# Layer norms with centred transposes, and an inverse transform on half of its rows

**Profiler page.** The page is one execution under the profiler, slowest core; times in us unless marked ns, Lnnn a source line. Parts: engine busy times, 40 slices in busy tenths (PEclk is TensorE's granted clock), DMA queues, the critical chain, the costliest instruction groups (busy, mean ns, idle before and its releaser), DMA issues. The chain is left out here.

```text
span 584.2 us, 7567 instructions; the slowest of 8 cores (573.9 to 584.2 us)
## 1 busy us (share of the span) xinstructions
PE 493.9 (85%) x2737; PEld 365.7 (63%) x2737; DVE 303.6 (52%) x802; ACT 191.0 (33%) x417; POOL 52.6 (9%) x43
## 2 busy tenths in 40 slices
PE   3999989999999775989994869988998995677964
PEld 1697877687986341487972457758997763264521
DVE  3798799646734525323140844403410454873756
ACT  4313002212021112441130643312240137872685
POOL 6202140000000000630000030000000000200011
PEclk9999989999999886966698859999997996866566
DMA  8600004330734421599107002467956720000002
GB/s 250 220 1 1 0 1 116 99 104 4 210 106 130 136 53 47 151 297 337 49 7 159 2 0 108 163 185 169 261 203 141 137 55 1 1 2 0 2 0 83
DMA packets 36168, 58.31 MB, mean 100 GB/s; under 512 B 2196, under 2 KB 31044, under 8 KB 35204
## 3 DMA queue, kind: packets, MB, share of 16 engines
q1 hardware_dynamic: 28196, 47.51, 28.4%
q10 hardware_dynamic: 7936, 10.32, 6.8%
HBM read 35.57 MB, written 22.25 MB: 99 GB/s over the span
## 5 line engine op out<-in xcount | busy, mean ns | idle before, releaser
L497 PE MATMUL psum<-stream_high,wconv_high 128*98 128x392 f32 (+1 forms) x248 | 81.2, 327 | 0.0
L497 PE MATMUL psum<-stream_low,wconv_high 128*98 128x392 f32 (+1 forms) x248 | 80.1, 323 | 0.0
L497 PE MATMUL psum<-stream_high,wconv_low 128*98 128x392 f32 (+1 forms) x248 | 80.0, 323 | 0.0
L145 PE MATMUL psum<-small_consts 128*128 128x320 f32 x122 | 40.3, 484 | 10.0 <-DMA small_consts<-small_in 10.0
L1344 ACT ACTIVATE xt<-psum,shift,rstd 112x96 f32<-112x96 f32 x112 | 39.2, 435 | 21.1 <-DVE shift L1371 21.0
L538 PE MATMUL psum<-band,vt 112*32 112x336 f32 (+6 forms) x312 | 40.5, 647 | 6.5 <-DMA band<-image 6.5
L497 PEld LDWEIGHTS psum<-stream_high,wconv_high 128*98 128x98 f32 x248 | 41.6, 168 | 5.8 <-issue 2.1
L497 PEld LDWEIGHTS psum<-stream_high,wconv_low 128*98 128x98 f32 x248 | 41.5, 167 | 4.0
L497 PEld LDWEIGHTS psum<-stream_low,wconv_high 128*98 128x98 f32 x248 | 41.7, 168 | 3.8
L145 PEld LDWEIGHTS psum<-small_consts 128*128 128x128 f32 x122 | 25.0, 212 | 21.3 <-DMA small_consts<-small_in 10.0
L538 PEld LDWEIGHTS psum<-band,vt 112*32 112x32 f32 x312 | 21.9, 132 | 24.6 <-issue 21.1
(11 more groups left out here) (254 smaller groups left out, 885.5 us busy)
## 6 DMA issues: line engine op xcount, KB each, us to landing
band<-image SPq DMA_DIRECT2D x30, 224.0 KB, 3.8
image<-prob SPq DMA_DIRECT2D x12, 392.0 KB, 4.3
turn<-rowf SPq DMA_DIRECT2D x6, 768.0 KB, 3.4
turn<-rowf ACTq DMA_DIRECT2D x6, 768.0 KB, 6.5
colin<-turn SPq DMA_DIRECT2D x12, 336.0 KB
colin<-turn ACTq DMA_DIRECT2D x12, 336.0 KB
m<-m_in SPq DMA_DIRECT2D x1, 3584.0 KB, 17.9
ma<-ma_in SPq DMA_DIRECT2D x1, 3584.0 KB, 27.5
```

What stands on the lines that cost most here:

```text
L145: nc.tensor.matmul(out[:, 0:WARM_COLS], s.k["ident"][:, :], s.small_consts[:, 0:WARM_COLS], start=True, stop=True)
L497: last = nc.tensor.matmul(ps(key)[0:2 * TAPS, 0:2 * pairs * QV], wconv[w][:, first:first + 2 * TAPS], rows if pairs == QC else rows[:, :, ...
```

**Starting point.**

- median of 3 runs: 586.88 us (586.4 to 587.25)
- profiled execution, its own time: 585.96 us
- span of the core shown: 584.2 us
- TensorE (PE) busy: 493.9 us, 85%
- VectorE (DVE) busy: 303.6 us, 52%
- ScalarE (ACT) busy: 191.0 us, 33%
- moved by DMA: 58.31 MB, mean 100 GB/s

**Task.**

```python
def _ln_t(v, eps=1e-5):
    m = jnp.mean(v, axis=-1, keepdims=True)
    s = jnp.var(v, axis=-1, keepdims=True)
    return (v - m) / jnp.sqrt(s + eps)
...
    h = jax.nn.relu(_bn(jnp.einsum('bnc,hc->bnh', x, w1), ...))
    X = jnp.fft.fft(h, axis=1, norm='ortho')
    xr = jax.nn.relu(X.real * rd - X.imag * idg + rb)
    xi = jax.nn.relu(X.imag * rd + X.real * idg + ib)
    y = jnp.fft.ifft(xr + 1j * xi, axis=1, norm='ortho').real.astype(jnp.float32)
    o = jnp.einsum('bnh,ch->bnc', y, w2)
...
t = t + _L2_attn_ref(_ln_t(t), ...)
t = t + _L2_ffn_ref(_ln_t(t), ...)
t = t + _L3_attn_ref(_ln_t(t), ...)
t = t + _L3_ffn_ref(_ln_t(t), ...)
```

**Modification.** In the norm, the four transposes of a chunk become four products with a constant matrix, the identity minus 1/96, so that the turned chunk has its mean taken off already. ScalarE squares the 384 columns at once, VectorE sums them per token, ScalarE takes the root of the mean of squares, and VectorE takes the reciprocal and multiplies the whole chunk by it with a broadcast. In the inverse transform, each frequency is joined with the conjugate of its mirror after the rectification, so that 29 of the 56 rows are enough; `inv1`, its stores and the second turn's loads have 29 rows (32 with padding), and `inv2` does two tokens' rows in one product of 112 columns. The forward transform keeps all 56 rows, in another order. Layer 1 writes its normed chunk in the order in which it lies in the target.

```diff
+KH = W // 2 + 1
+KHP = 32
+SPECTRA = [[0, W // 2, 1, 2, W - 1, W - 2, 3, W - 3]]
+SPECTRA += [[4 * n, 4 * n + 1, W - 4 * n, W - 4 * n - 1, 4 * n + 2, 4 * n + 3, W - 4 * n - 2, W - 4 * n - 3]
+            for n in range(1, NC2)]
+HALVES = [[f for f in chunk if f < KH] for chunk in SPECTRA]
+KEPT = [len(chunk) for chunk in HALVES]
+FIRST = [sum(KEPT[:n]) for n in range(NC2)]
...
         x_done(pe, c)
         take(pe, ("turned", c))
         for i in range(4):
-            last = nc.tensor.transpose(ps(("turned", c))[0:PR, i * C:(i + 1) * C],
-                                       x[:, c * CH + i * PR:c * CH + (i + 1) * PR], s.k["ident"][0:C, 0:C])
+            last = nc.tensor.matmul(ps(("turned", c))[0:PR, i * C:(i + 1) * C],
+                                    x[:, c * CH + i * PR:c * CH + (i + 1) * PR], s.k["center"][:, :],
+                                    start=True, stop=True)
         last.then_inc(filled(("turned", c)), 1)
...
 def norm_scalar(nc, s, act, full, ps, emptied, out, shaped=lambda src: src, **to_out):
     def turn(c):
 
-        act.wait_ge(s.moments_ready, c + 1)
-        nc.scalar.activation(s.std[:, 4 * c:4 * c + 4], s.moments[:, 4 * c:4 * c + 4, 1], ACT.Sqrt,
-                             bias=s.k["eps"][0:PR, :]).then_inc(s.std_ready, 1)
+        full(act, ("turned", c))
+        if c >= 2:
+            act.wait_ge(s.sums_ready, c - 1)
+        nc.scalar.activation(s.squares[c % 2][:, :], ps(("turned", c))[0:PR, 0:4 * C],
+                             ACT.Square).then_inc(s.squares_ready, 1)
 
     def scale(c):
-        act.wait_ge(s.rstd_ready, c + 1)
-        for t in range(4 * c, 4 * c + 4):
-            last = nc.scalar.activation(s.xt[:, t, 0:C], ps(("turned", c))[0:PR, (t % 4) * C:(t % 4 + 1) * C],
-                                        ACT.Identity, bias=s.shift[:, t:t + 1], scale=s.rstd[:, t:t + 1])
-        last.then_inc(emptied(("turned", c)), 1)
+
+        act.wait_ge(s.sums_ready, c + 1)
+        nc.scalar.activation(s.std[:, 4 * c:4 * c + 4], s.sums[:, 4 * c:4 * c + 4], ACT.Sqrt,
+                             bias=s.k["eps"][0:PR, :], scale=1.0 / C).then_inc(s.std_ready, 1)
...
-def norm_vector(nc, s, dve, link, full, ps):
+def norm_vector(nc, s, dve, link, ps, emptied):
     def turn(c):
-        full(dve, ("turned", c))
-        for t in range(4 * c, 4 * c + 4):
-            last = nc.vector.bn_stats(s.stats[:, t, :], ps(("turned", c))[0:PR, (t % 4) * C:(t % 4 + 1) * C])
-        link(last)
-        for t in range(4 * c, 4 * c + 4):
-            last = nc.vector.bn_aggr(s.moments[:, t, :], s.stats[:, t, :])
-        last.then_inc(s.moments_ready, 1)
+        dve.wait_ge(s.squares_ready, c + 1)
+        nc.vector.tensor_reduce(s.sums[:, 4 * c:4 * c + 4], s.squares[c % 2][:, :].rearrange("p (t c) -> p t c", c=C),
+                                AX.X, ALU.add).then_inc(s.sums_ready, 1)
 
     def scale(c):
 
         at = slice(4 * c, 4 * c + 4)
         dve.wait_ge(s.std_ready, c + 1)
         link(nc.vector.reciprocal(s.rstd[:, at], s.std[:, at]))
-        nc.vector.scalar_tensor_tensor(out=s.shift[:, at], in0=s.moments[:, at, 0], scalar=-1.0,
-                                       in1=s.rstd[:, at], op0=ALU.mult, op1=ALU.mult).then_inc(s.rstd_ready, 1)
+        nc.vector.tensor_tensor(s.xt[:, at, 0:C], ps(("turned", c))[0:PR, 0:4 * C].rearrange("p (t c) -> p t c", c=C),
+                                s.rstd[:, at].unsqueeze(2).broadcast_to([PR, 4, C]),
+                                ALU.mult).then_inc(emptied(("turned", c)), 1)
...
                 def inv1(n):
                     for i in range(4):
                         moved(pe, ("dft2", n, i))
-                    by_frequency("inv1", k["ma"], spec[n % R], n)
+                    for i in range(0, KEPT[n], 2):
+                        key = ("inv1", n, i // 2)
+                        take(pe, key)
+                        for e in range(min(2, KEPT[n] - i)):
+                            f = FIRST[n] + i + e
+                            last = nc.tensor.matmul(ps(key)[:, e * HF:(e + 1) * HF], k["ma"][:, f * 128:(f + 1) * 128],
+                                                    spec[n % R][:, i + e, :], start=True, stop=True)
+                        last.then_inc(filled(key), 1)
 
                 def inv2(n):
 
                     for half in range(2):
                         take(pe, ("inv2", n, half))
-                        for e in range(NB2):
+                        for e in range(NB2 // 2):
                             if n == 0 and half == 0 and e == 0:
                                 stay_warm(nc, s, ps(("inv2", n, half)), TURN_WAIT)
                                 pe.wait_ge(turn_first[1], 32)
-                            if half == 0 and e == (NB2 // 2 if n == 0 else 0):
+                            if half == 0 and e == (NB2 // 4 if n == 0 else 0):
                                 pe.wait_ge(rowin_loaded[n % R], 32 * (n // R + 1))
-                            last = nc.tensor.matmul(ps(("inv2", n, half))[0:C, e * W:(e + 1) * W],
+                            last = nc.tensor.matmul(ps(("inv2", n, half))[0:C, 2 * e * W:2 * (e + 1) * W],
                                                     rowin[n % R][:, e, half * C:(half + 1) * C],
                                                     k["fi"][:, :], start=True, stop=True)
                         last.then_inc(filled(("inv2", n, half)), 1)
...
+        def load_rows(eng, n):
+            split = NB2 // 4 if n == 0 else NB2 // 2
+            for a in range(0, NB2 // 2, split):
+                for part in range(2):
+                    dram = s.turn_dram[1]
+                    src = bass.AP(dram.tensor, dram.offset + (part * RI + n * NB2 + 2 * a) * KHP * HF,
+                                  [(HF, 2 * KHP), (2 * KHP * HF, split), (1, HF)])
+                    eng.dma_start(rowin[n % R][part * RI:(part + 1) * RI, a:a + split, :], src).then_inc(
+                        turn_first[1] if n == 0 and a == 0 else rowin_loaded[n % R], 16)
...
+                def paired(n, slot, count, ours, mirror, o, turn):
+
+                    full(dve, mirror)
+                    other = mirrored[turn][:, 0:count, :].rearrange("p n h -> p (n h)")
+                    folded = nc.vector.tensor_scalar(other, ps(mirror)[:, o:o + count * HF], 0.0, k["sign"][:, :],
+                                                     ALU.max, ALU.mult)
+                    if ours != mirror:
+                        folded.then_inc(emptied(mirror), 1)
+                        moved(dve, mirror)
+                        full(dve, ours)
+                    else:
+                        link(folded)
+                    last = nc.vector.scalar_tensor_tensor(
+                        out=spec[n % R][:, slot:slot + count, :].rearrange("p n h -> p (n h)"),
+                        in0=ps(ours)[:, 0:count * HF], scalar=0.0, in1=other, op0=ALU.max, op1=ALU.add)
+                    return last
+
                 for n in range(NC2):
-                    for i in range(4):
-                        key = ("dft2", n, i)
-                        full(dve, key)
-                        if n >= R and i == 0:
-                            full(dve, ("inv1", n - R, 3))
-                        nc.vector.tensor_scalar(spec[n % R][:, 2 * i:2 * i + 2, :].rearrange(
-                            "p n h -> p (n h)"), ps(key)[:, 0:2 * HF], 0.0, None, ALU.max).then_inc(
-                                emptied(key), 1)
+                    keys = [("dft2", n, i) for i in range(4)]
+                    full(dve, keys[0])
+                    if n >= R:
+                        full(dve, ("inv1", n - R, -(-KEPT[n - R] // 2) - 1))
+                    if n == 0:
+                        nc.vector.tensor_scalar(spec[0][:, 0:2, :].rearrange("p n h -> p (n h)"),
+                                                ps(keys[0])[:, 0:2 * HF], 0.0, None, ALU.max).then_inc(
+                                                    emptied(keys[0]), 1)
+                        paired(0, 2, 2, keys[1], keys[2], 0, 0).then_inc(emptied(keys[1]), 1)
+                        paired(0, 4, 1, keys[3], keys[3], HF, 1).then_inc(emptied(keys[3]), 1)
+                    else:
+                        paired(n, 0, 2, keys[0], keys[1], 0, 0).then_inc(emptied(keys[0]), 1)
+                        paired(n, 2, 2, keys[2], keys[3], 0, 1).then_inc(emptied(keys[2]), 1)
+
...
+    out["center"] = (np.eye(C) - 1 / C).astype(np.float32)
...
-    out["f1"] = parts(whole, -1).astype(np.float32)
-    out["fi"] = parts(whole, 1)[:, 0:W].astype(np.float32)
+    order, halves = sum(SPECTRA, []), sum(HALVES, [])
+    out["f1"] = parts(whole[:, order], -1).astype(np.float32)
+    back = parts(whole, 1)[:, 0:W]
+    out["fi"] = np.zeros((2, 2, KHP, 2, W), np.float32)
+    for part in range(2):
+        for parity in range(2):
+            out["fi"][part, parity, 0:KH, parity] = back[part * RI:part * RI + W][halves]
```

(44 more changed lines are left out.)

74 lines of the change are left out of this document (31 added, 43 removed).

**After the run.** The edit saved 3.0% of the run time.

The changed kernel took 569.18 us (median of 4 runs, 564.76 to 570.13) against 586.88 us before (also four runs). The ratio is 0.9696, with a 95% interval of 0.9663 to 0.9729: 3% faster. The profiled execution took 570.13 us, and the span of its slowest core was 568.2 us. TensorE was busy 488.0 us (493.9 before), VectorE 300.4 (303.6), ScalarE 160.4 (191.0), and DMA moved 52.13 MB (58.31). Some executions of every kernel fall in a slower state, in which the cores of a die show a lower granted clock than the others: the ratios here are of the other, fast executions alone, the medians of all.

What follows compares the result with a forecast made beforehand. The prediction held that nothing single bounds the program, each stage having its own limit. Its terms, -6 - 9 - 4 + 1.1, summed to -17.9 us, so 569.0 us, with a range of 561 to 577.

Steps and rivals of the forecast that it cites:

- second forward and first inverse product: Where these two products alternate: half the inverse work goes, whole loads become the limit, gain 6 us rather than 9.2.
- The 9.2 us of work: TensorE work said to go where forward and inverse products alternate: about 27/56 of seven groups, roughly 9.2 us.
- the last inverse loop: Last inverse stage: half the records, less dearer turns, net 1.0 us over seven chunks plus 2 us: 9 us gained.
- its drain: After the filter's last products, where TensorE idles: the new norm's shorter ScalarE work was to save about 2 us.
- 2 us more where the clock is low or the first load is smaller: Last inverse stage: an estimated extra gain of 2 us on top of the net 1.0 us over seven chunks.
- the norm after layer 1: End of layer 1: one square replaces four ScalarE scalings, shortening the drain after the last products by about 2 us.
- linear attention: At clock 0.56 a turn goes from 0.82 to about 1.6 us, costing some 3 us, less 2 us in its drain.
- norm after the feed-forward part: The norm after the feed-forward layer was to come out even, with no gain or loss.
- The rival that did not come: Inverse stages: TensorE gaps lower the clock and doubled turns cost 6 us more, about 592 us; chance of slower 0.03.
- three drains: Idle ends of norm stages after layer 1, after the filter and in the linear attention: about 2 us saved in each.

**Why the prediction was right in its sum and wrong in several of its terms.**

The forecast was 569.0 us, with a range of 561 to 577; 569.18 us was measured. That the sum came so near is luck: two of its terms missed by several microseconds in opposite directions.

**The main cause.** Of the two parts of the change, the inverse transform on half the rows makes the kernel faster, and the new norm does not. With the half inverse alone and the old norm the kernel took 566.33 us, a ratio to before of 0.9666 (0.9607 to 0.9725); the whole change has 0.9696 (0.9663 to 0.9729). With the new norm alone it took 588.17 us, a ratio of 1.0053 (1.0019 to 1.0088).

**Right: second forward and first inverse product, forecast -6 us, measured -5.5.** The reasoning was that 9 us of TensorE work would go and that loads, which stay whole, would take a third of it back. The stage fell from 49.1 to 43.6 us while TensorE's busy time in it fell from 37.14 to 29.17 us, and its waits grew from 2.8 to 6.2 us (medians of eight cores). The 9.2 us of work were a slip, as 27/56 of seven groups of 2.84 us are 9.6; 8.0 us went.

**Too small: the last inverse loop, forecast -9 us and -2 us for its drain (the part behind the last turn, in which TensorE idles), measured -14.9.** The mis-sized term is the one of "2 us more where the clock is low or the first load is smaller". The loop begins at 441 us, and the stretch that the forecast read, busy 20.18 of 21.00 us at full clock, begins at 456 us: the slow head was not in it. The work itself was sized fairly. A chunk's row products went from 2.85 to 1.70 us (forecast 1.5), the turn from 0.49 to 0.94 us, and with the products split again to their old width, loads small as after, the loop grew by 7.2 us and the clock stayed up. The drain fell from 7.6 to 5.3 us, as forecast. With the old norm put back the loop took 38.3 us, so 12.2 of the 14.9 us are the half inverse's and 2.7 us the norm's. What is left of the half inverse's share is put down to the smaller loads. Before, waits of up to 1.2 to 1.9 us for the first rows came with 7 to 10 us at TensorE's lower level, 1.2 GHz, on all eight cores; after, the waits are 0.2 to 0.9 us and the clock stays at 2.4 GHz. With each of these loads made twice, the waits were 1.9 and 3.2 us on the slowest core, the lower level was back for 7 to 10 us on every core, and the loop grew by 7.7 us. That larger loads bring both the waits and the lower level back is shown by this. How the loss divides into waiting and clock is not, since the run changed both, and neither is it shown that the wait is what lowers the clock: elsewhere in the kernel after, a wait of 2.54 us left it at 2.4 GHz.

**Wrong sign: the norm after layer 1, forecast -2 us, measured +4.7.** The step that failed is that only the drain of this stage would change. It priced the doubled turn in the inverse loop and in the linear attention, but left it out here, and took the clock of this stage as given. The drain did shorten, from 9.3 to 5.3 us, twice what was forecast; but up to the last turn the stage went from 15.0 to 24.0 us. Eight records cost 1.67 us at the lower level, against 0.50 us for four at the full one, and with them TensorE limits the stage: its period went from 2.03 to 3.71 us. On five of eight cores the clock did not rise during any of the seven turns, although TensorE was busy 26.53 of 29.50 us on one of them; before, it was up after two turns at the latest. Two runs bear this out. With the turns as plain transposes again, which leaves out the mean, and the rest as after, the stage took 20.1 us. With more dummy products ahead, so that the same work entered at the full level, it took 18.4 us and held that level for at least 16 us, but began 6 us later, and the kernel gained little or nothing (a ratio of 0.9657, 0.9592 to 0.9723, against 0.9696).

**Small misses that cancel: linear attention forecast +1 us, measured +2.4; norm after the feed-forward part forecast even, measured -2.3.** In the first, TensorE at its lower level is the limit in both kernels, and the turn went from 0.82 to 1.65 us as forecast; but the seven chunks lost 5.7 us (from 19.3 to 25.0) in place of 3, as the turns of all seven are paid in full. The drain gave back 2.5 us, near the 2 assumed. In the second, the clock was a little higher than before, 0.79 against 0.74 (medians of the eight cores), and the period of a chunk fell from 2.03 to 1.86 us.

**The rival that did not come.** The forecast's way to the other side was that gaps would bring the clock down in the inverse stages, for about 592 us. Where forward and inverse products alternate, TensorE's clock was 1.00 on the slowest core, and 0.96 or more as a mean over the stage on every core; in the last loop it was up for the first 33 us. The clock did cost time, in layer 1's norm, where TensorE had few gaps.

**What the sum hid.** The new norm is two changes with opposite signs. The kernel after with plain transposes, which leaves out the mean and so is no replacement, took 552.36 us. That is 14 us less than with the old norm, which is what one square, one sum and one broadcast product are worth (with layer 1's new order of writing) where no mean is taken off; 3 to 4 us of it come in each of the four norm stages. It is also about 16 us less than with the centring products, 0.027 of the time, which is what they cost; most of that is in layer 1 (20.1 against 28.9 us) and in the linear attention (26.7 against 32.6 us). The prediction named both directions but sized both too small: 6 us of gain in three drains, and 3 us of cost in the linear attention plus 2.5 in the loop.

The Trainium skill, in "TensorE: Matmul & The Clock Gate", section "What's actually happening", says that the throttled clock is the default and activity releases it. This case agrees for the longer row of dummy products, behind which layer 1's stage started at the full level, and for the loop with the transposes. For the loop with centring products in layer 1 it does not: TensorE was busy nine tenths of 29.5 us and stayed at 0.50. The same page, section "Part 4: PE-mode transpose", says that transposes do not count as busy in the same way and that the full clock does not engage for them. By that, a loop with products in their place should bring the clock up sooner. Here the measurement decides the other way, for a loop in which other products stand between the turns: with transposes the clock was up by the third turn, with products during the fourth at the earliest.

**What to carry to other kernels.**

A forecast should be kept by stage and checked by stage, since a total that is right to 0.2 us can hold errors of +7 and -4. A stage is to be read from its first product: here a row that began 15 us into the loop hid its slow head. Before a transpose is turned into a product, count what it leaves on TensorE: in fp32 here, eight records for four, and ask in each loop whether TensorE is the limit at the clock that it really gets there. Smaller transfers at the head of a stage can be worth more than their waits: here the stretch at the lower clock came back when the loads were made twice, and did not when only the products were split again.

**What was not expected of the hardware.**

- The granted clock did not rise in a stretch where TensorE was nearly always busy: 26.53 of 29.50 us at 0.50. What it did depended on the kind of work and on the level at which the stretch was entered: with transposes it was up 3.6 to 7.0 us into the stage on all of 24 cores in three kernels, with centring products 13.2 us at the earliest on 32 cores in four kernels and on eight of them not at all; the stage took 18.4 us entered high, 28.9 us entered low. What in the products makes the difference stays open; no run here separates it.
- The cores of one execution differ by this alone: the same stage took 24.5 us on the core where the clock rose at the fourth turn, 26.2 and 26.3 us on the two where it rose at the fifth, and 28.9 to 29.3 us where it rose at none.
- Writing layer 1's normed chunk in the order in which it lies in the target took ScalarE from 0.97 to 0.53 us a chunk; ScalarE was not the limit.
